# q and k projections of passes 1 to 3 by seven block products, with block sums on VectorE

## The edit

In passes 1 to 3 the q/k product is cut into 16 blocks b: two heads (rows a = 1, 2) of q (b even) or k (b odd), two halves of 512 tokens (columns s = 1, 2), and the 2048 input rows in two halves. Each block is made of seven products of 8 matmuls, not of eight: four of them take sums of weight blocks as weights, four take sums of token blocks as moving data. `weight_sum` makes the weight sums on VectorE, four for each block, 128x1024 bf16 each, during the block before; `x_sum` makes those of the tokens, 16 for each pass, 128x1024 bf16, during the v groups, into the buffer of the next pass's x. Bank E (0 or 1 in turn) gathers products 1, 6, 7 and 4, bank 2 holds product 2 and then 5 and 3. ScalarE copies bank 2 with the bias to z11, z22 and z12 (`snap`), VectorE adds bank E to it (`add`), ScalarE takes exp of that, and VectorE ends with min and max (`finish`); the fourth result, 21, is read from bank E by ScalarE alone. Products 6, 7 and 4 go on in bank E once `add` has read it. The copy of k's tokens (`ktok`) goes from VectorE to ScalarE. Two v groups and two feed-forward groups are run between products of the first and behind the last block, and the last units of attention are done behind the feed-forward groups 98 to 101. A q/k chunk of the ring is freed by product 4 of its second block. Pass 0 is as before.

```diff
+def product(b, j):
+    k = (1, 7, 2, 4, 5, 6, 3)[j]
+    bl = b - 1 if k in (7, 4) else b
+    return (bl, k) if 0 <= bl < NBL else None
+def steps(p):
+    for b in range(NBL + 1):
+        for j in range(7 if b < NBL else 4):
+            yield b, j
+
...
+        for i in range(QK0):
+            users[1 if i == QK0 - 1 else (1, 0, 2)[i % 3]].append(("g", p, i))
+        for b in range(NBL):
+            users[b % 2].append(("E", p, b))
+            users[2] += [("G", p, b), ("F", p, b)]
+        for i in range(FO0, NG):
+            users[(0, 2, 1)[(i - FO0) % 3]].append(("g", p, i))
...
+def hooks(b, j):
+    out, sc, kv = {0: (2 * b - 5, None, None), 1: (None, None, 2 * b - 4),
+                   2: (None, 2 * b - 3, None), 3: (2 * b - 4, None, None),
+                   5: (None, None, 2 * b - 3), 6: (None, 2 * b - 2, None)
+                   }.get(j, (None, None, None))
+    return [w if w is not None and 0 <= w < 2 * H else None for w in (out, sc, kv)]
+TAIL = {FO0 + 2: (None, 30, 29), FO0 + 3: (29, 31, 30), FO0 + 4: (30, None, 31),
+        FO0 + 5: (31, None, None)}
+
...
+        with ExitStack() as cx:
+            ws = [sb(f"ws{i}", [128, 1024], BF16, cx) for i in range(8)]
...
         with ExitStack() as cx:
+            ez = [sb(f"ez{i}", [128, 512], BF16, cx) for i in range(2)]
+            z11 = sb("z11", [128, 512], F32, cx)
+            z12 = sb("z12", [128, 512], F32, cx)
+            z22 = sb("z22", [128, 512], F32, cx)
...
+        def x_sums(p):
+            return big[(2 * p + 2) % 3]
+        def sum_place(b, i):
+            return ws[(4 * b + i) % 8]
...
-                    sync.wait_ge(s_mm, (p - 1) * NG)
+                    sync.wait_ge(s_mm, MM["P", p - 1, NBL - 1, 4])
...
-                    gpsimd.wait_ge(s_mm, 8 * (c - 2))
+                    gpsimd.wait_ge(s_mm, chunk_done(c - 3))
...
+            def snap(p, b, k):
+                n = 3 * n_block(p, b) + {2: 1, 5: 2, 3: 3}[k]
+                z, c, a = {2: (z11, "11", 0), 5: (z22, "22", 1), 3: (z12, "12", 0)}[k]
+                scalar.wait_ge(s_mm, MM["P", p, b, k])
+                if b > 0:
+                    scalar.wait_ge(s_kq, KQ[p][b - 1, c])
+                else:
+                    scalar.wait_ge(s_yd, p * 32)
+                h = b // 2 * 2 + a
+                scalar.activation(z[:, :], pj_of("G" if k == 2 else "F", p, b)[:, :],
+                                  AF.Identity, bias=(bq1, bk1)[b % 2][:, h:h + 1]
+                                  ).then_inc(s_snap, 1)
+            def exp_of(p, b, c):
+                n = KQ[p][b, c]
+                if n > 64 * p + 2:
+                    scalar.wait_ge(s_kq, n - 2)
+                if c == "21":
+                    h = b // 2 * 2 + 1
+                    e = pj_of("E", p, b)
+                    scalar.wait_ge(s_mm, MM["P", p, b, 4])
+                    if b > 0:
+                        scalar.wait_ge(s_kq, KQ[p][b - 1, "21"])
+                    scalar.activation(z21[:, :], e[:, :], AF.Identity,
+                                      bias=(bq1, bk1)[b % 2][:, h:h + 1])
+                    scalar.activation(ez[n % 2][:, :], e[:, :], AF.Exp,
+                                      bias=(bq, bk)[b % 2][:, h:h + 1]
+                                      ).then_inc(s_c21, 1)
+                    return
+                z = {"11": z11, "12": z12, "22": z22}[c]
+                scalar.wait_ge(s_add, sum_added(p, b, c))
+                scalar.activation(ez[n % 2][:, :], z[:, :], AF.Exp,
+                                  bias=minus1[:, :]).then_inc(s_exp, 1)
+            def k_tokens(u):
+                scalar.wait_ge(s_kt, u + 1)
+                if u >= 2:
+                    scalar.wait_ge(s_kv, u - 1)
+                scalar.copy(ktok[u % 2][:, :], pxt[u % 2][:, 0:512]).then_inc(s_kft, 1)
+            def scores_done(p, w):
+                u = p * 2 * H + w
+                k_tokens(u)
+                state_first(u, w // 2)
+            def products(p, b, j):
+                _, sc, kv = hooks(b, j)
+                if j == 0 and b > 0:
+                    exp_of(p, b - 1, "12")
+                if j == 1 and b > 0:
+                    exp_of(p, b - 1, "22")
+                if j == 2 and b < NBL:
+                    snap(p, b, 2)
+                if j == 3 and b < NBL:
+                    exp_of(p, b, "11")
+                if j == 3 and b > 0:
+                    exp_of(p, b - 1, "21")
+                if j == 4:
+                    snap(p, b, 5)
+                if j == 6:
+                    snap(p, b, 3)
+                if kv is not None and j != 1:
+                    state_rest(p * 2 * H + kv)
+                if j == 2:
+                    _, _, kv = hooks(b, 1)
+                    if kv is not None:
+                        state_rest(p * 2 * H + kv)
+                if sc is not None:
+                    scores_done(p, sc)
...
+            def x_sum(p, c):
+                x = xbuf(p)[:, 0:NT * T].rearrange("p (k t) -> p k t", t=T)
+                i, q = divmod(c, 4)
+                k = 2 * q
+                def raw(kh, th):
+                    return x[:, kh * 8 + k:kh * 8 + k + 2, th * 512:th * 512 + 512]
+                def made(n):
+                    c0 = n * 4096 + k * 512
+                    return x_sums(p)[:, c0:c0 + 1024].rearrange("p (k t) -> p k t", t=512)
+                if c == 0:
+                    if p == 1:
+                        vector.wait_ge(s_xc, 2 * MT)
+                    else:
+                        for r in range(2):
+                            vector.wait_ge(s_xt[r], 16 * 4 * (p - 1))
+                done = 16 * (p - 1)
+                if i == 0:
+                    a, b, out = raw(0, 1), raw(0, 0), made(0)
+                elif i == 1:
+                    a, b, out = raw(1, 1), raw(0, 1), made(2)
+                elif i == 2:
+                    vector.wait_ge(s_xs, done + q + 1)
+                    a, b, out = raw(1, 1), made(0), made(1)
+                else:
+                    vector.wait_ge(s_xs, done + 8 + q + 1)
+                    a, b, out = raw(1, 0), made(1), made(3)
+                vector.tensor_tensor(out, a, b, ALU.subtract).then_inc(s_xs, 1)
+            def weight_sum(p, b, i):
+                c = p * NCHUNK + 4 + b // 2
+                w = ring[c % 3]
+                base = b % 2 * 4096
+                def quarter(a, kh):
+                    c0 = base + kh * 2048
+                    return w[:, c0:c0 + 2048].rearrange(
+                        "p (k c) -> p k c", c=256)[:, :, a * 128:a * 128 + 128]
+                def made(n):
+                    return sum_place(b, n)[:, :].rearrange("p (k c) -> p k c", c=128)
+                if i == 0:
+                    vector.wait_ge(s_w[c % 3][b % 2 * 2], 16 * (c // 3 + 1))
+                    vector.wait_ge(s_w[c % 3][b % 2 * 2 + 1], 16 * (c // 3 + 1))
+                    if b == 0:
+                        for k in range(4):
+                            vector.wait_ge(s_ys[k], 16 * 8 * p)
+                if b >= 2:
+                    vector.wait_ge(s_mm, MM["P", p, b - 2, (5, 6, 3, 7)[i]])
+                if i in (1, 2):
+                    vector.wait_ge(s_ws, 4 * n_block(p, b) + i)
+                x, y, op = ((quarter(1, 0), quarter(1, 1), ALU.add),
+                            (made(0), quarter(0, 0), ALU.subtract),
+                            (quarter(0, 1), made(1), ALU.subtract),
+                            (quarter(0, 0), quarter(1, 0), ALU.subtract))[i]
+                vector.tensor_tensor(made(i), x, y, op).then_inc(s_ws, 1)
+            def add(p, b, c):
+                z = {"11": z11, "12": z12, "22": z22}[c]
+                e = pj_of("E", p, b)
+                k, n = {"11": (1, 1), "12": (6, 3), "22": (7, 2)}[c]
+                vector.wait_ge(s_mm, MM["P", p, b, k])
+                vector.wait_ge(s_snap, 3 * n_block(p, b) + n)
+                vector.tensor_tensor(z[:, :], e[:, :], z[:, :], ALU.add
+                                     ).then_inc(s_add, 1)
+            def finish(p, b, c):
+                n = KQ[p][b, c]
+                a, s = int(c[0]) - 1, int(c[1]) - 1
+                u = pair_unit(p, b, a, s)
+                h = b // 2 * 2 + a
+                z = {"11": z11, "12": z12, "22": z22, "21": z21}[c]
+                if c == "21":
+                    vector.wait_ge(s_c21, n_block(p, b) + 1)
+                else:
+                    vector.wait_ge(s_exp, exps_made(p, b, c))
+                if b % 2:
+                    vector.wait_ge(s_a, u - 3)
+                    dst = k_unit(h, s)
+                else:
+                    vector.wait_ge(s_out, u - 7 if (a, s) == (1, 1) and b > 0 else u - 3)
+                    dst = q_unit(p, h, s)
+                vector.scalar_tensor_tensor(dst[:, :], ez[n % 2][:, :], 1.0, z[:, :],
+                                            ALU.min, ALU.max).then_inc(s_kq, 1)
+            def products(p, b, j):
```

(175 more changed lines are left out.)

171 lines of the change are left out of this document (116 added, 55 removed).

## The computation

```python
def attn(x, Wq, bq, Wk, bk, Wv, bv, Wo, bo):      # H = 16 heads of 128, chunks of C = 128 tokens
    q, k, v = (x @ Wq + bq), (x @ Wk + bk), (x @ Wv + bv)     # (B, S, H, 128) each
    qf, kf = elu(q) + 1.0, elu(k) + 1.0
    kv = einsum('bnchd,bnche->bnhde', kf, vc)
    kv_ex = cumsum(kv, axis=1) - kv               # state of the chunks before; ksum_ex the same
    inter = einsum('bnchd,bnhde->bnche', qf, kv_ex)
    A = where(causal, einsum('bnchd,bnkhd->bnhck', qf, kf), 0.0)
    out = (inter + einsum('bnhck,bnkhe->bnche', A, vc)) / (z_inter + z_intra + 1e-6)
    return out @ Wo + bo

def ffn(x, W, ln_w, ln_b):
    xn = layernorm(x) * ln_w + ln_b
    return xn @ clip(round(W / mean(abs(W))), -1, 1)

xn = layernorm(x)
x = x + attn(xn, ...) * silu(ffn(xn, W, ln_w, ln_b))
```

## The kernel as it stood

| | |
|---|---|
| time, two runs | 2482.7 and 2484.69 us, median 2483.7 |
| the profiled execution's own time | 2474.11 us |
| its span on the slowest core, core 6 | 2472.5 us (cores 2452.1 to 2472.5) |
| mean granted TensorE clock, core 6 | 0.991 |
| busy: PE, DVE, ACT | 2405.2 us (97%), 1212.1 us (49%), 697.3 us (28%) |
| chain that ended last | PE 91% (L949 48%, L963 36%), DMA 6%, DVE 1% |
| q/k matmuls (L963) | 4096, in four stages of 1024 |

### Its profile

The page is one execution under the profiler, slowest core; times in us unless marked ns, Lnnn a source line. Parts: engine busy times, 40 slices in busy tenths (PEclk is TensorE's granted clock), DMA queues, the critical chain, the costliest instruction groups (busy, mean ns, idle before and its releaser), DMA issues.

```text
span 2472.5 us, 39179 instructions; the slowest of 8 cores (2452.1 to 2472.5 us)
## 1 busy us (share of the span) xinstructions
PE 2405.2 (97%) x13130; PEld 1171.1 (47%) x13130; DVE 1212.1 (49%) x2576; ACT 697.3 (28%) x1241; POOL 245.3 (10%) x452
## 2 busy tenths in 40 slices
PE   5999999999999999999799999999889999999998
PEld 2445555444444555544344455554334445554443
DVE  5225777655422555555442355555553245555443
ACT  3145554223201444322100233432120034342000
POOL 0110000111100000011110000001111000000110
PEclk9999999999999999999899999999999999999999
DMA  8987866887734444489975444358998344434552
GB/s 209 212 207 169 186 160 177 233 229 184 160 77 79 84 86 86 102 219 219 167 146 93 94 78 78 77 134 212 197 181 159 77 82 84 86 86 109 158 158 73
DMA packets 194850, 346.59 MB, mean 140 GB/s; under 512 B 114784, under 2 KB 114784, under 8 KB 186464
## 3 DMA queue, kind: packets, MB, share of 16 engines
q0 software_dynamic: 56320, 201.36, 39.3%
q1 hardware_dynamic: 119040, 109.08, 17.6%
q10 hardware_dynamic: 19296, 33.66, 5.6%
HBM read 411.14 MB, written 41.94 MB: 183 GB/s over the span
## 4 chain that ended last, share of the span: by engine, by line
PE 91%; DMA 6%; DVE 1%; issue 1%; DVEq 0%; POOL 0%; SPq 0%; POOLq 0%; ACTq 0%
PE pj L949 48%; PE pj L963 36%; DMA y<-xy 3%; DMA xy<-x 2%; PE pa L984 1%; PE px L977 1%; PE po L1015 1%; PE px L996 1%; PE po L1012 1%; DMA ring<-w_v 1%; PE pj L1042 1%; DMA xln<-x 1%; DVE bst L672 0%; DVE to L853 0%; PE pz L1012 0%
## 5 line engine op out<-in xcount | busy, mean ns | idle before, releaser
L949 PE MATMUL pj<-ring,big 128*128 128x512 bf16 x6144 | 1346.0, 381 | 34.3 <-DVE to L853 28.3
L949 PEld LDWEIGHTS pj<-ring,big 128*128 128x128 bf16 x6144 | 601.3, 98 | 761.8 <-issue 55.3
L963 PE MATMUL pj<-big,ring 128*128 128x512 bf16 x4096 | 923.3, 379 | 0.0
L963 PEld LDWEIGHTS pj<-big,ring 128*128 128x128 bf16 x4096 | 391.0, 98 | 429.9 <-issue 2.4
L704 DVE TENSOR_TENSOR big<-pj,brow 128x512 bf16<-128x512 f32 x128 | 88.3, 690 | 329.4 <-PE pj L949 329.4
L839 DVE SCALAR_TENSOR_TENSOR tf<-pj,r,c_b 128x512 f32<-128x512 f32 x128 | 95.0, 747 | 180.0 <-PE pj L949 156.1
L523 ACT ACTIVATE ee<-pj,bk 128x512 f32<-128x512 f32 x128 | 87.9, 687 | 275.9 <-PE pj L963 275.9
L523 ACT ACTIVATE ee<-pj,bq 128x512 f32<-128x512 f32 x128 | 87.9, 687 | 266.4 <-PE pj L963 266.4
L554 ACT ACTIVATE sg<-tf 128x512 bf16<-128x512 f32 x128 | 78.9, 628 | 285.3 <-DVE tf L839 263.9
L454 POOL DMA_DIRECT2D ring<-w_qk x128 | 67.8, 545 | 899.7 <-PE pj L963 532.0
L861 DVE TENSOR_TENSOR xy<-to,xy 128x512 f32<-128x512 f32 x128 | 88.6, 692 | 109.7 <-DMA xy<-x 90.1
(11 more groups left out here) (82 smaller groups left out, 1558.6 us busy)
## 6 DMA issues: line engine op xcount, KB each, us to landing
ring<-w_qk POOLq DMA_DIRECT2D x128, 512.0 KB, 9.5
ring<-w_v POOLq DMA_DIRECT2D x64, 512.0 KB, 10.5
stg<-w_f SPq DMA_DIRECT2D x32, 1024.0 KB, 6.8
ring<-wscf POOLq DMA_DIRECT2D x64, 512.0 KB, 7.0
ring<-w_o POOLq DMA_DIRECT2D x64, 512.0 KB, 10.2
xy<-x ACTq DMA_DIRECT2D x128, 256.0 KB, 5.1
y<-xy POOLq DMA_DIRECT2D x128, 256.0 KB, 7.1
xln<-x SPq DMA_DIRECT2D x28, 1024.0 KB, 8.6
```

The source lines that it names most:

```text
L949: last = tensor.matmul(bank[:, :], src(k, m), ring[c % 3][:, k * 512:(k + 1) * 512], start=(k == 0), stop=(k == NT - 1))
L963: last = tensor.matmul(bank[:, :], ring[c % 3][:, base + k * 256:base + k * 256 + 128], x[:, k * T + tok:k * T + tok + 512], start=(k == 0 ...
```

## Forecast, written ahead of the run

The prediction took TensorE to bound the q/k stage before, with VectorE nearly full after: 2484 us, less 82 for matmuls removed, plus 29 of new TensorE idle time, gives 2431 us, range 2404 to 2478.

## Timing with the edit

Run time went down by 1.6%.

The changed kernel took 2453.8 us (median; 2481.9 us before on the same chips). The ratio is 0.9837, with a 95% interval of 0.9804 to 0.9871: 40 us less. The profiled execution took 2443.9 us; its slowest core is core 2 with 2442.3 us (cores 2408.0 to 2442.3).

The account below looks back on a forecast made before the run.

Parts of the forecast that it names:

- the likeliest case: Whole kernel: faster by over 2%, chance 0.52, against 0.42 for within 2% and 0.06 for slower by over 2%.
- The matmuls saved: q/k stages of three passes: 128 fewer matmuls in each, 384 x 0.215 = 82 us, all on TensorE's path.
- The weight sums' price: VectorE in a q/k stage: 64 weight sums of 1024 bf16 elements at 0.69 us each, 44 us in all.
- The waits in the blocks: q/k blocks: VectorE has work for 12.7 of 14.2 us; new TensorE idle time 0.6 us a block, 48 x 0.6 = 29 us.
- The slower case: VectorE's weight sums: one element a step, 1.28 us each, kernel about 2515 us; slower by over 2% had chance 0.06.

## Afterwards

### Why the prediction was right, and where its sum was wrong

The forecast was 2431 us with a range of 2404 to 2478 us; 2453.8 us was measured. The direction held and the time lies in the range, but the saving was 40 us where 53 were forecast: 1.6%, where the likeliest case was put at just over 2%. That the time came out so near is in part luck. The forecast took 29 us of loss, all of it in the blocks; 11 us were lost there, and up to 32 us at two places that it did not price. The main cause of the shorter time is that 384 large matmuls are gone, 82 us; the main cause of what is missing is 21 us of waits and of half clock at the ends of the three q/k stages, 7 us at each.

**The matmuls saved.** The prediction took 384 matmuls of 0.215 us off TensorE's path, 82 us. This term was right: with two of 16 matmuls left out of each q/k group of the old kernel, and nothing added, the three stages fell from 254.0 to 226.4 us each, the mean span of the cores by 82 us and the time of the slowest core by 75 us (ratio 0.970).

**The weight sums' price.** The prediction priced a sum of 128x1024 bf16 at 0.69 us, from a bf16 copy that ran faster than float32 work. It took 0.682 us, where a float32 sum of 512 elements takes 0.689 us, so two bf16 elements go in the time of one float32 element:

```profile
L1054 DVE TENSOR_TENSOR z<-pj,z 128x512 f32<-128x512 f32 x43 | 29.6, 689 | 16.3 <-ACT z L701 15.6 <-PE pj L1419 0.6
...
L1044 DVE TENSOR_TENSOR ws<-ring 128x1024 bf16<-128x1024 bf16 x28 | 19.1, 682 | 0.0
```

The Trainium skill (VectorE: DVE Perf Modes, "The perf-mode tier table") puts tensor_tensor on bf16 at twice the rate of float32, 1224 ns for 2048 elements; the trace agrees with the rate. The slower case, one element a step at 1.28 us, did not occur.

**The waits in the blocks.** A block is the seven products that make q or k of two heads. This term of the sum was mis-sized, and its reason did not hold. The prediction expected VectorE to be nearly full, 12.7 of 14.2 us a block, and TensorE to wait 0.6 us a block for it, 29 us. A steady block took 14.54 us on core 6; 56 large matmuls at 0.2147 us and 40 small ones of attention at 0.057 us are 14.30 us. What is lost in each block is one gap of about 0.2 us, ahead of an outer product (the small matmuls that make the attention state); four of 13 steady blocks lose 0.3 us more. Without the four groups moved into them, the stages took 230.5, 230.1 and 229.6 us where 226.4 were possible: 11 us in all three, 0.2 us a block. VectorE was 83% busy in the 210 us looked at inside the stage, not 89%, and busy for 189.8 us of the whole stage, where the prediction had summed 203. When 56 of its 64 weight sums were left out, which took it from 83% to 68%, the blocks with the longer gap all but vanished and the three stages together fell by 2.5 us. So VectorE's queue cost 2.5 of the 29 us that it was charged with; the gap in every block, some 8.5 us, stayed, and its cause is open.

**The seam, which the prediction left out.** The seam is the place where a q/k stage ends, three on each of the eight cores. The prediction looked for waits in the blocks only, not there. The new order puts the attention of the last units behind feed-forward groups 98 to 101, and there an outer product follows the outputs of the unit before it at once, though it must wait until VectorE has normalised them. In the steady blocks one or two products lie between the two. So TensorE stands still once for 1.1 us until ScalarE releases a bank, and then twice for 2.0 us; at about the end of the first of these two the granted clock falls to 1.2 GHz for 3.4 us in 19 of the 24 seams, 1.7 us of work lost in each. The 25 us behind each q/k stage lose 7.4, 7.4 and 7.2 us, where they lost 0.3 us before: 21 us more in the three passes. That the adjacency makes the two waits of 2.0 us was shown by moving it: with the last attention steps spread out, one group of 16 matmuls apart, the seams lost 1.6 us each, and 2.6 to 3.0 us with one outer product put half a group behind the outputs before it.

**What was given back behind it.** The remaining loss, 11 us in the profiled executions, lies in the two stretches between the q/k stages, later than 25 us behind them: 19.5 and 19.2 us of waits against 13.9 and 14.2 us before, mean of eight cores. They are in the main TensorE's waits for VectorE's output sums (25.0 us in the two stretches, 16.6 before), and VectorE waits for the loads of x (70.5 us, 60.6 before). VectorE's longest waits between the stages of pass 1 and 2, core 6, before and then after:

```profile
DVE xy L861 <- DMA xy<-x: 34.3, 7, 20.3
```

```profile
DVE xy L1233 <- DMA xy<-x: 42.4, 5, 24.2
```

The chain of waits of the kernel after on the same core, 1180 to 1215 us, in order of time (start, us, what):

```profile
1164.06 29.50 DMA y<-xy
...
1193.62 8.64 DMA xy<-x
...
1202.97 0.69 DVE to L1225
...
1203.91 11.27 PE pj L1340 x41
```

A store of y that stands for 29.5 us on the chain holds the buffer into which x is loaded next; then come the load, the sum, and TensorE. A store of y takes 7.3 us from issue to landing in the median. About half of these 11 us may be chance: the profiled execution of the kernel before was 5.6 us quicker, on the mean of its cores, than 13 others of it. The granted clock has a part too: between 1000 and 1950 us the cores were granted 1.2 GHz for 27.3 us on the mean, 5.6 of them at the seams, against 15.4 us before; at half speed the 6 us more behind the seams are 3 us of work. The old kernel with fewer matmuls had 0.8 and 4.8 us more in the same two stretches than that one execution, and over its executions gave next to nothing back. A kernel without these loads and stores was not tried, so the cause of the 11 us stays open; that part of it lies in the transfers is read from the traces and not shown by a run.

**What taking the seam's waits away returned.** With the steps one group apart 15 us of waits went at the seams, but 9.0 us of new ones came, 3.6 to 14.1 us on a core: TensorE waited for the transposes (by DMA) of the attention outputs, which now were made later. That leaves 6 us; the mean span fell by 5.5. With one outer product half a group later there were none of these. 12 us went at the seams and the mean span fell by 5 us; in the last pass, where nothing is loaded for a next one, all of the 4.6 us stayed, and in the two stretches between the stages the losses were 4 us larger than in the changed kernel beside it. Whether that is given back to the transfers, as the traces suggest, or differs from one execution to the next, one profile of each can't tell.

**The account.** 82 us possible; 11 us lost inside the stages, 21 to 22 us at the seams, 11 us in the stretches behind: 38 to 39 us left, and the mean span of the cores in the profiled executions fell by 38 us. Over all executions that count it fell by 45 us (2466.2 to 2421.3), which leaves about 5 us for the stretches behind; the slowest core's time fell by 40 us. The largest part of what is missing is lost at the seam, and why TensorE waits there is shown. What it costs is not shown as firmly: taking 12 to 15 of its 21 us away returned only 5 to 6.

### What to carry to other kernels

When a pipelined stage is rewritten, look at its last iterations as closely as at its steady state: a dependent pair that work separates in the loop may stand side by side in the drain, and three drains cost here twice what 48 blocks did. Price the ideal by leaving the work out of the old kernel; it tells in one run whether a missing saving lies in the new scheme or in what follows. When a wait is taken away by doing steps later, look for what waits for these steps: here 9 of 15 us came back that way. And compare an account with more than one execution: the stages repeated within about 1 us, the stretches with heavy transfers between them did not.

### What the runs showed of the hardware

- A VectorE sum of two bf16 tensors of 128x1024, both read in runs of 128 out of every 256 columns, took 0.682 us, as long as a float32 sum of 128x512 (0.689 us).
- Waits of 2.0 us were enough for the clock to fall, but not each time. In three profiled executions of the changed kernel TensorE waits at each seam for 1.1 us, some 8 us later for 2.0 us, and 5 to 6 us later for 2.0 us again. In 42 of 72 seams the clock granted fell from 2.4 to 1.2 GHz for 3.4 us, from 0.3 us before to 1.3 us behind the end of the first wait of 2.0 us, and in none behind the second (with the weight sums left out, once behind the second). In the other 30, with the same waits, it stayed. With the 2.0 us waits cut to 0.6 us or less, and the one of 1.1 us still there, it stayed at 2.4 GHz in all 48 seams of the two kernels with the steps apart. Core 6 around the last seam, first with the half-group spacing, then the changed kernel:

```profile
core 6: us, PE busy (x) PEld busy (x) DVE busy (x) ACT busy (x) POOL busy (x), PEclk, DMA share, GB/s
...
2150.00:2300.00 150.00, 147.29 (x749) 69.99 (x763) 70.76 (x136) 27.76 (x49) 19.27 (x36) 1.00 0.57 145
```

```profile
2150.00:2300.00 150.00, 144.79 (x787) 70.27 (x785) 79.37 (x170) 34.97 (x63) 17.12 (x32) 0.99 0.52 125
```

The mean granted clock of the stretch is 1.00 against 0.99.
